# Products that nobody reads, put into five of TensorE's waits at the end of a decoder layer

## The edit

Five calls of `spin`, with 14, 6, 2, 26 and 18 products, are put into TensorE's program after the loop. `wkv_keys(15)` moves behind `gate_up(14, 0, 1)`. Each call first waits for the silu that reads the bank it writes.

```diff
             attention_out(b, 0)
             attention_out(b, 1)
+        spin(13, 16, 14)
         gate_up(14, 0, 0)
+        gate_up(14, 0, 1)
         wkv_keys(15)
-        gate_up(14, 0, 1)
+        spin(14, 4, 6)
         gate_up(14, 0, 2)
         gate_up(14, 0, 3)
         down(13, 0, 0)
         down(13, 0, 1)
         down(13, 1, 0)
         down(13, 1, 1)
+        spin(14, 8, 2)
         gate_up(14, 1, 0)
         gate_up(14, 1, 1)
         gate_up(14, 1, 2)
         wkv_back(15, 0)
         wkv_back(15, 1)
         gate_up(14, 1, 3)
+        spin(14, 16, 26)
         gate_up(15, 0, 0)
         gate_up(15, 0, 1)
         gate_up(15, 0, 2)
...
         gate_up(15, 1, 1)
         gate_up(15, 1, 2)
         gate_up(15, 1, 3)
+        spin(15, 16, 18)
         down(15, 0, 0)
         down(15, 0, 1)
         down(15, 1, 0)
```

## The program it belongs to

```python
def _L0_ffn_ref(x, w_gate, w_up, w_down, ln_weight):
    ...
    h = jax.nn.silu(bit_linear(x, w_gate)) * bit_linear(x, w_up)
    h = rms_norm(h, ln_weight)
    return bit_linear(h, w_down)
x = x + _L0_attn_ref(_layernorm(x, axis=-1), ...)
x = x + _L0_xattn_ref(16, 256, 512, L0_xattn_w, L0_xattn_u, _layernorm(x, axis=-1), ctx_2048)
x = x + _L0_ffn_ref(_layernorm(x, axis=-1), ...)
```

## The kernel as it stood

| | us |
|---|---|
| median of 3 runs | 1038.88 (1038.7 to 1045.11) |
| profiled execution, own time | 1040.61 |
| its span in the profile | 1039.3 |
| TensorE products busy in the span (PE) | 873.9 (84%) |
| VectorE busy (DVE) | 852.9 (82%) |
| ScalarE busy (ACT) | 660.2 (64%) |
| GpSimd busy (POOL) | 456.0 (44%) |

### One profiled run, no edit

The page is one execution under the profiler, slowest core; times in us unless marked ns, Lnnn a source line. Parts: engine busy times, 40 slices in busy tenths (PEclk is TensorE's granted clock), DMA queues, the critical chain, the costliest instruction groups (busy, mean ns, idle before and its releaser), DMA issues.

```text
span 1039.3 us, 22269 instructions
## 1 busy us (share of the span) xinstructions
PE 873.9 (84%) x8460; PEld 526.6 (51%) x8460; DVE 852.9 (82%) x1614; ACT 660.2 (64%) x1162; POOL 456.0 (44%) x494
## 2 busy tenths in 40 slices
PE   6985555858899999999989898989899999997775
PEld 3444334545555555555555555656555555553332
DVE  4766495899898989898989898989898989888954
ACT  0227746265767777676868585858585858594633
POOL 1110213226364646464646363646455454546532
PEclk9986676969999999999999999999999999998987
DMA  9977243110425151514132322324151415142122
GB/s 337 412 245 252 107 160 102 44 64 14 85 77 116 56 109 63 104 68 108 64 88 83 79 92 71 101 56 115 49 123 40 112 41 130 33 92 69 34 72 61
DMA packets 119387, 107.18 MB, mean 103 GB/s; under 512 B 91792, under 2 KB 94720, under 8 KB 118128
## 3 DMA queue, kind: packets, MB, share of 16 engines
q1 hardware_dynamic: 116320, 100.64, 33.7%
q10 hardware_dynamic: 2336, 2.52, 0.8%
q0 software_dynamic: 624, 2.59, 0.7%
HBM read 65.62 MB, written 10.75 MB: 73 GB/s over the span
## 4 chain that ended last, share of the span: by engine, by line
PE 33%; ACT 19%; DVE 18%; issue 11%; POOL 7%; DMA 5%; SPq 1%; DVEq 0%; ACTq 0%; POOLq 0%
PE bank L558 10%; PE bank L666 7%; PE bank L646 6%; PE bank L577 5%; ACT arena L926 4%; POOL sums L1827 4%; DMA wide<-wide 3%; ACT junk L981 2%; ACT junk L986 2%; DVE amax L1449 2%; DVE fs L1493 2%; ACT L930 2%; POOL sums L1864 2%; DVE wide L1339 2%; DVE junk L1484 2%
## 5 line engine op out<-in xcount | busy, mean ns | idle before, releaser
L646 PE MATMUL bank<-w_up_gate,qT 128*128 128x512 bf16 x1024 | 238.0, 383 | 22.7 <-DMA qT<-q_tok 17.9
L1844 POOL TENSOR_TENSOR work<-junk,lnw 128x512 f32<-128x512 f32 x128 | 180.4, 1432 | 156.7 <-DVE junk L1484 134.7
L646 PEld LDWEIGHTS bank<-w_up_gate,qT 128*128 128x128 bf16 x1024 | 98.2, 99 | 136.0 <-DMA qT<-q_tok 19.2
L666 PE MATMUL bank<-w_down,work 128*128 128x512 bf16 x512 | 128.4, 400 | 22.6 <-ACT junk L981 13.3
L558 PE MATMUL bank<-wide,wq_sb 128*128 128x256 f32 x512 | 115.9, 385 | 18.9 <-DVE rows L1383 18.9
L926 ACT ACTIVATE arena<-bank 128x384 f32<-128x384 f32 x256 | 104.8, 497 | 36.8 <-PE bank L577 36.7
L608 PE MATMUL bank<-wo_sb,wide 128*128 128x512 f32 x256 | 117.5, 613 | 2.5 <-DVE wide L1376 2.5
L1484 DVE TENSOR_TENSOR junk<-bank,junk 128x512 f32<-128x512 f32 x128 | 86.4, 684 | 37.5 <-PE bank L646 31.9
L558 PEld LDWEIGHTS bank<-wide,wq_sb 128*128 128x128 f32 x512 | 97.2, 192 | 38.3 <-issue 25.4
L965 ACT ACTIVATE work<-work,fs 128x2048 f32<-128x2048 f32 x32 | 63.8, 1995 | 82.2 <-DVE fs L1506 82.2
L577 PE MATMUL bank<-wide,k_win 32*128 32x128 f32 x1536 | 69.0, 315 | 54.3 <-ACT arena L926 30.9
(11 more groups left out here) (155 smaller groups left out, 1508.5 us busy)
## 6 DMA issues: line engine op xcount, KB each, us to landing
sums<-in_xT SPq DMA_DIRECT2D x8, 1024.0 KB, 11.3
wide<-in_xT SPq DMA_DIRECT2D x16, 512.0 KB, 4.1
wide<-wide SPq DMA_DIRECT2D x64, 128.0 KB, 2.1
out<-rows SPq DMA_DIRECT2D x32, 256.0 KB, 2.3
ctx_T<-in_ctxT SPq DMA_DIRECT2D x15, 512.0 KB, 3.6
rows<-in_x SPq DMA_DIRECT2D x15, 512.0 KB, 3.3
kv_b<-k_raw SPq DMA_DIRECT2D x64, 96.0 KB, 2.5
work<-in_wgT SPq DMA_DIRECT2D x4, 1024.0 KB, 7.4
```

The costliest lines, as they stand in the source:

```text
L646: last = te.matmul(bank[4 + k % 4][:, :], qT[:, c, t * P:(t + 1) * P], w_up_gate[:, m, c, cols], start=c == 0, stop=c == NC - 1)
L666: last = te.matmul(bank[6 + t][:, :], hid_T[:, t, c, :], w_down[:, c, :], start=c == 0, stop=c == NI - 1)
L1844: ge.tensor_tensor(hid_w[:, t, cols], hid[:, n % 2, :], lnw[:, cols], op=ALU.mult).then_inc(z_set.sem, 1)
```

## On the chip

The kernel needs nearly the same time, 0.48% less.

The changed kernel takes 1037.13 us (median of 20 runs, 1031.05 to 1042.27). The kernel before, run beside it, takes 1042.1 us (20 runs, 1038.36 to 1046.99). The ratio is 0.9952 with a 95% interval of 0.9934 to 0.9971: 5.0 us less, between 3.0 and 6.9. The median of before in these runs is 3.2 us above the 1038.88 that stood ahead of the prediction, so the difference is read from the ratio and not from medians of different sets of runs.

The account below looks back on a forecast made before the run. The prediction took the last 90 us, where TensorE waits five times and starts slowly after four, as all the change could touch. Gains of 0.3, 0, 0, 0.9 and 2.6 sum to 3.8 us: 1035.0 us, range 1032.2 to 1037.8.

Parts of the forecast that it names:

- The last wait: TensorE's fifth wait, ahead of the last down products: 18 added products keep the clock up, all 2.6 us come back.
- The fourth wait: TensorE's wait of 10.90 us near the end: 26 added products give 1.4 us of clock less 0.5, so 0.9.
- the overrun: At the fourth wait: the 26 added products take 11.4 us and run past the wait of 10.90 by 0.5 us.
- The clock term: Behind the fourth wait: gate and down products run back to back, and a clock kept up gives 1.4 us.
- The first wait: TensorE's wait of 6.99 us: of 1.6 us of clock only 0.3 counts, as ScalarE waited only 0.21.
- The second and third wait: TensorE's two waits between the first and the fourth: 0 us each; behind the second VectorE is busy 5.00 of 5.00 us.
- The sum: Over TensorE's five waits in the last 90 us: 3.8 us less, so 1035.0 us.
- The feared other side: In the added groups: the clock falls under the products too, each takes 0.88 us, time about 1060; slower by over 1%: 0.03.

## Afterwards

### Why the prediction was right, and where two of its terms were off

**The main cause.** The drain is the end of the program, behind its loop; it is measured here from the start of the last attention_out products to the end of the span. In the kernel before, TensorE's granted clock fell to 0.50 of full speed in the three longest waits of the drain and stayed there for the first microseconds of the work behind; with products that nobody reads in the waits it stood at 1.00. In the trace the drain fell from 99.28 to 95.06 us; the median time was 5.0 us less. With all the same instructions in the same order, but the added products cut from 256 to 32 columns, the clock fell to 0.50 again, the drain took 99.24 us, and the time stood at 1.0013 of before (0.9984 to 1.0041), against 0.9952 (0.9934 to 0.9971) with the full products. The Trainium skill, "TensorE: Matmul & The Clock Gate", section "What's actually happening", describes a gate with two rates, 1.2 and 2.4 GHz, set by how busy the engine has been; the two levels of the trace, 0.50 and 1.00, agree. The same page of the Trainium skill, section "Wait — 56ns, not 53.3ns?", gives 215.7 ns from one product of 512 columns to the next at full rate; here 32 of them take 1010.45 - 1003.53 = 6.92 us, 216 ns each.

**The last wait: right.** The prediction gave 2.6 us to the 18 products ahead of the last down products, because they lead straight to the last store. From the down products of batch 14 to the end the kernel went from 35.77 to 33.15 us, 2.62 less; with these 18 products alone in the kernel before it was 33.13.

**The fourth wait: right in kind, too low by 0.4.** The prediction gave 1.4 us of clock, less 0.5 for products that run past the end of the wait: 0.9. The part from the down products of batch 13 to those of batch 14 gained 1.28. The term that was mis-sized is the overrun: with 24 in place of 26 products the first reader of the gate products behind came 0.14 us earlier and the drain was 0.12 us shorter, so the 26 ran over by some 0.14. The clock term holds: 8.51 us for the gate products before, 7.08 for 32 products at full clock, which is 1.43, and 1.43 less 0.14 is close to the 1.28. The overrun came out too large because it counted 0.44 us for a product, taken from blocks whose duration holds the tail of the last product too. The groups of 26 and 18 took 11.39 and 7.93 us, so 0.43 for each product between, and 26 of them are 11.2 us and not 11.4 (an estimate). The wait was counted from such a tail's end as well, which makes it look shorter.

**The first wait: the size right, the cause not shown to be the one counted.** The prediction counted 0.3 us for a faster clock, as ScalarE had waited 0.21 us for the second gate product. The part gained 0.32. But with the narrow products, and the clock down (0.68 in the 4 us after the wait), the gain was 0.30: the transposes moved behind the second gate products are enough to give it, so the right size is in part luck. ScalarE's second silu came 18.92 us after the last attention_out products began, at either clock, for 19.22 in the kernel before. In the timeline of ScalarE with the full products the second silu is the last row:

```profile
954.03 0.63 ACT L991 ACTIVATE junk<-junk 128x512 f32<-128x512 f32 x1 [0.81 <-DVE junk L1489]
...
954.66 0.67 ACT L986 ACTIVATE junk<-bank,deq 128x512 f32<-128x512 f32 x1
```

With the narrow products, the busy times of the 4 us after the wait show a clock of 0.68 (behind the five engines' times):

```profile
951.00:955.00 4.00, 4.00 (x13) 1.57 (x13) 2.73 (x6) 2.73 (x3) 3.12 (x3) 0.68 0.34 75
```

and the timeline of ScalarE there is the same, later by 0.82 us as the whole drain is:

```profile
954.85 0.63 ACT L991 ACTIVATE junk<-junk 128x512 f32<-128x512 f32 x1 [0.81 <-DVE junk L1489]
...
955.48 0.67 ACT L986 ACTIVATE junk<-bank,deq 128x512 f32<-128x512 f32 x1
```

In both the second silu follows the squares at once: with the new order ScalarE has no wait left there that a faster clock could shorten. Whether the clock alone, in the old order, would have given the same 0.3 is not shown.

**The second and third wait: right.** The prediction gave them nothing, as VectorE works without a pause behind the second. (It took the second for a slow start; the clock fell only after the first microsecond of the down products.) With only the first three groups in place, the down products of batch 13 took 7.08 us instead of 8.77, and the gate products of batch 15 began 0.33 us earlier, just the 0.3 of the order. For the third wait, of 0.61 us, the prediction names no reason; there was no slow start behind it to give back, as the four gate products there took 1.04 us before and after.

**The sum.** 0.32 + 1.28 + 2.62 = 4.22 us in the trace, for 3.8 predicted; measured over 20 runs each, 5.0 with an interval of 3.0 to 6.9. That the time itself, 1037.13 us, lies within 1032.2 to 1037.8 is partly luck: the prediction started from 1038.88, the kernel before stood at 1042.1 in the later runs, and from there 3.8 us less would have been 1038.3. (1038.88 - 3.8 is 1035.08, for the 1035.0 stated.) What the trace does not settle is whether the mean is above 4.2. It may be, since the kernel before pays a changing price: with the last 18 products alone, the part up to the down products of batch 14 took 64.95 us for 63.51, on the same instructions, because the clock stayed down longer after the first and the fourth wait. The full change has no such price in its trace. The feared other side, a clock that falls under the products themselves, did not come with 256 columns: it stood at 1.00 through the 11 us of the fourth group.

**The 4.28 us ahead of the drain**, by which the profiled execution of the change was shorter besides the 4.22, are, as far as the runs show, no gain of the change. That execution was among its fastest, 1032.12 us for a median of 1037.13, and the kernel with narrow products, whose program has the same number of instructions, began its drain at 936.56 us in its profiled execution and still is no faster than before over its 12 runs.

### What to carry to other kernels

A long wait of TensorE cost twice in this drain: the wait, and the slow start behind it. Products without a reader took the second cost away, but it counted only where TensorE's work leads to the end: two of the five groups gave 3.9 of 4.2 us, and two others made some 3 us of work faster, in the kernel without the fourth and fifth, with no gain beyond the 0.3 of the new order. Size the groups by the wait, look at who reads the first product behind it, and when an added piece comes with a change of order, test the order by itself.

### What the runs showed of the hardware that was not expected

The clock fell under the narrow products: in the kernel with 32 columns TensorE counts as busy 3.60 of 3.60 us between 984.0 and 987.6, and the granted clock there is 0.53. It can also fall behind a wait, under real work. In the kernel before, the clock was 1.00 through the wait of 2.61 us and through the first microsecond of the down products of batch 13, and 0.50 from 967.5 to 970.0 us, while TensorE was busy without a pause; so those products did not start slowly, they were slowed on the way. The row of that wait (the clock stands behind the five engines' times):

```profile
963.50:966.00 2.50, 0.00 (x0) 0.00 (x0) 2.50 (x5) 2.48 (x3) 0.00 (x0) 1.00 0.00 0
```

A product of 32 columns is also far dearer than an eighth of one of 256: 18 of them took 4.10 us at a clock of 1.00, for 7.93. The same wait does not always meet the same clock: after 2.6 us of waiting the down products of batch 13 ran at full speed in one execution (7.08 us) and at 0.66 over their first 5 us in another (8.77), on the same instructions up to there. And before the drain, where all kernels run the same work, the profiled executions reached it between 935.74 and 942.12 us, so that a difference of 4 us between two spans is no evidence by itself.
